# A two-layer graph network on 8 cores: one ring of PSUM banks, a new load and queue order, and attention weights kept in PSUM

## The chip, the cores and the metric

The kernel runs on the 8 cores of one Trainium2 chip, each with 16 of the 128 graphs, with no exchange between them. The metric is device time in microseconds of the slowest core. One core has TensorE (PE, matmuls), VectorE (DVE), ScalarE (ACT), GpSimd (POOL) and SyncE (SP, which issues DMAs). Each engine runs its own queue strictly in order and waits for others by semaphores; all waits and all orders here are written out by hand.

## The reference

```python
adj_tri = jnp.triu(adj, k=1); diag_mask = jnp.triu(adj, k=0) - adj_tri
h = x                                        # (128, 128, 384) fp32
for l in range(2):
    u_left = einsum('bih,bjh->bij', h, h @ W_left[l].T) / sqrt(384)
    u_right = einsum('bih,bjh->bij', h, h @ W_right[l].T) / sqrt(384)
    u = u_left * (adj_tri + diag_mask) + u_right * swapaxes(adj_tri, 1, 2)
    e = exp(u) * adj
    attention = e / (sum(e, axis=2) + 1e-10)
    ctx = attention @ (h @ W_lin[l].T + b_lin[l])
    h = relu((ctx - mean) / (std + 1e-3) * ln_a[l] + ln_b[l])
out = layernorm(x + h)
```

## The kernel before

**Units.** A core's 16 graphs are four quads of four graphs. A unit is one layer of one quad; the eight units run in the order (0,0) (0,1) (0,2) (1,0) (0,3) (1,1) (1,2) (1,3), as (layer, quad). The last unit works in halves and has orders of its own.

**Matmuls.** All products are made of three matmuls of high and low parts (`three_passes`, lines 410 to 413), so each fp32 operand is split: ScalarE copies the high part, another engine subtracts it for the low part. In a unit TensorE runs six groups `sides(u, k)` (nine matmuls of 512 columns each: h times W_left and W_right, three row blocks of each), four linear blocks `linear(u, b)` (nine of 384, one per graph: h W_lin), four score blocks `scores(u, b)` (nine of 256), and four contexts `context(u, b)` (three of 386), which run between the groups of the next unit, where `context_after` puts them. The order in a unit is groups, `linear` 0, scores, `linear` 1 to 3.

**Banks.** Groups rotate through three PSUM banks `ps_g`; even linear blocks go to `ps_h`, odd ones to a bank of `ps_g`; scores to `ps_u` (two banks, left scores in the first 128 words of each graph's 256, right ones in the second); contexts to `ps_c`. A group's bank is free when VectorE has made its low part (`sides_low`, L773), a linear block's when VectorE has added the bias into SBUF (`linear_sum`, L784).

**Softmax.** VectorE merges left and right scores in `ps_u` (`select_scores`, L803) and masks them into the SBUF tile `score` (`mask_scores`, L812); ScalarE takes the exponential in place (L621); VectorE multiplies by the adjacency (`attention`, L820); ScalarE copies the high half `p_hi` (L630), VectorE subtracts the low half `p_lo` (`attention_low`, L828).

**Norms.** ScalarE copies a context out (`take_context`, L642); VectorE makes the statistics, GpSimd the power (`deviation`, L1145). In layer 0 VectorE normalises (L881) and turns blocks of 32x32 (`turn_blocks`, L889), SP moves them by 16 DMAs (`move_blocks`, L363), and ScalarE applies scale, shift and relu (`relu_affine`, L578) as the next layer's input; `h_high` (L571) and GpSimd's `h_low` (L1129) split it. In layer 1 VectorE, ScalarE and GpSimd share scale, shift, residual and the final norm (L896 to L952, L1156, L1161).

**Queues around the change.** SP first loads W_left's and W_right's six blocks of layer 0 (512-byte pieces), the three chunks of x of quad 0, W_lin, the table `row_tab`, quad 0's masks, x of quad 1, `col_tab`, layer 1's weights, quad 1's masks. GpSimd makes the masks (`make_masks`, L1174 to L1179, three steps) in one queue with `h_low` and `linear_low` (L1134): those of quads 1 and 2 a unit ahead, that of quad 3 in unit 4, behind the first `h_low`. ScalarE splits the next input behind groups 3 to 5 where it is x, and behind group 4 and `linear_high` 0 where it is layer 1's.

## Time and profile before

| | us |
|---|---|
| median of 3 runs | 241.97 (240.86 to 242.0) |
| the profiled execution | 240.79 |
| its span, slowest core (7) | 238.7 |
| spans of the 8 cores | 236.3 to 238.7 |
| TensorE busy on core 7 | 212.1 |
| VectorE busy on core 7 | 164.9 |

The page and the answers below are of core 7 unless they name another. Times run from the span's start; a busy time of TensorE includes the overlap of pipelined matmuls, so starts of matmuls, not their lengths, show its pace. PE in a row is a matmul, SPq a DMA being issued.

### The profile page before, as it was taken

The page shows a single profiled execution, that of the slowest core. Times are in us where ns is not written, and L with a number is a line of the kernel's source. Part 1 is how long each engine was busy: PE and PEld are TensorE (multiplying, and loading weights), DVE is VectorE, ACT ScalarE, POOL GpSimd, SP SyncE. Part 2 cuts the span into 40 slices and gives each one's busy share as a digit, 9 for nine tenths or more (in the row PEclk, how much of TensorE's full clock was granted, in tenths as well). Part 3 has the DMA queues.
Part 4 walks back from the last instruction along what each step waited for, and adds up shares of the span by engine and source line. Part 5 has one row for each costly group of instructions (what it writes and reads, how often), then busy time and mean ns, then how long its engine had stood idle before and what let it go on. Part 6 is the DMA issues. An engine that isn't in the chain of part 4 may idle for free.

```text
span 238.7 us, 3313 instructions; the slowest of 8 cores (236.3 to 238.7 us)
## 1 busy us (share of the span) xinstructions
PE 212.1 (89%) x1168; PEld 185.8 (78%) x1168; DVE 164.9 (69%) x365; ACT 115.0 (48%) x209; POOL 110.2 (46%) x115
## 2 busy tenths in 40 slices
PE   7897978999899979999999899999799899999710
PEld 2486955899788968899788788898788899989600
DVE  2553782459643894449669995359669987999794
ACT  4463723450545615450646078263546278633652
POOL 2004099354310714053419775045328366597672
PEclk9999999999999999999999999999999999999985
DMA  5999820000124002330123003500120080300042
GB/s 126 258 337 294 280 90 2 0 3 1 40 77 151 0 0 77 73 118 0 49 70 104 1 0 120 146 0 0 43 67 24 1 246 22 132 0 3 0 165 99
DMA packets 13664, 19.22 MB, mean 81 GB/s; under 512 B 1744, under 2 KB 11728, under 8 KB 13648
## 3 DMA queue, kind: packets, MB, share of 16 engines
q1 hardware_dynamic: 13648, 19.01, 26.6%
q8 instruction: 9, 0.15, 0.3%
q14 instruction: 7, 0.06, 0.1%
HBM read 12.72 MB, written 3.15 MB: 66 GB/s over the span
## 4 chain that ended last, share of the span: by engine, by line
PE 38%; DVE 28%; POOL 9%; issue 8%; DMA 7%; ACT 4%; SPq 4%; POOLq 0%; DVEq 0%; ACTq 0%
PE ps_g L411 11%; PE ps_g L413 11%; PE ps_g L412 11%; DMA adj_nat<-adj_pair 7%; DVE y L881 4%; DVE den L860 3%; DVE z_t L889 2%; POOL sd L1145 2%; DVE stat_o L926 2%; DVE y L918 2%; DVE g_lo L773 2%; DVE y L896 2%; DVE y L904 2%; POOL h_lo L1129 2%; PE ps_c L411 2%
## 5 line engine op out<-in xcount | busy, mean ns | idle before, releaser
L773 DVE TENSOR_TENSOR g_lo<-ps_g,g_hi 128x512 fp32r<-128x512 f32 (+1 forms) x54 | 34.0, 629 | 47.6 <-ACT g_hi L602 47.5
L411 PE MATMUL ps_g<-h_hi,ws_hi 128*128 128x512 f32 (+1 forms) x144 | 52.9, 367 | 1.4 <-POOL h_lo L1129 1.4
L412 PE MATMUL ps_g<-h_lo,ws_hi 128*128 128x512 f32 (+1 forms) x144 | 52.6, 365 | 0.0
L413 PE MATMUL ps_g<-h_hi,ws_lo 128*128 128x512 f32 (+1 forms) x144 | 52.5, 365 | 0.0
L602 ACT ACTIVATE g_hi<-ps_g 128x512 fp32r<-128x512 f32 (+1 forms) x54 | 29.7, 550 | 43.2 <-PE ps_g L413 40.8
L1134 POOL TENSOR_TENSOR lin_lo<-lin,lin_hi 128x384 fp32r<-128x384 f32 x30 | 29.3, 989 | 37.4 <-ACT lin_hi L612 37.4
L1129 POOL TENSOR_TENSOR h_lo<-h,h_hi 128x512 fp32r<-128x512 f32 x21 | 28.4, 1359 | 34.8 <-ACT h_hi L571 34.8
L411 PEld LDWEIGHTS ps_g<-h_hi,ws_hi 128*128 128x128 f32 x144 | 27.1, 188 | 6.2 <-POOL h_lo L1129 2.6
L411 PE MATMUL ps_u<-g_hi,h_hi 128*128 128x256 f32 x96 | 27.4, 285 | 4.3 <-DVE g_lo L773 4.3
L413 PEld LDWEIGHTS ps_g<-h_hi,ws_lo 128*128 128x128 f32 x144 | 27.1, 188 | 4.6
L412 PEld LDWEIGHTS ps_g<-h_lo,ws_hi 128*128 128x128 f32 x144 | 27.1, 188 | 3.4
L412 PE MATMUL ps_u<-g_lo,h_hi 128*128 128x256 f32 x96 | 26.9, 280 | 0.0
L413 PE MATMUL ps_u<-g_hi,h_lo 128*128 128x256 f32 x96 | 26.8, 280 | 0.0
L612 ACT ACTIVATE lin_hi<-lin 128x384 fp32r<-128x384 f32 x31 | 15.7, 521 | 21.1 <-DVE lin L784 21.1
L411 PEld LDWEIGHTS ps_u<-g_hi,h_hi 128*128 128x128 f32 x96 | 18.1, 189 | 5.3 <-DVE g_lo L773 5.3
L411 PE MATMUL ps_g<-wl_hi,h_hi 128*128 128x384 f32 x42 | 14.8, 351 | 5.9 <-DVE lin L784 5.9
L621 ACT ACTIVATE score<-score 128x512 f32<-128x512 f32 (+2 forms) x10 | 5.4, 546 | 28.9 <-DVE score L812 28.9
L571 ACT ACTIVATE h_hi<-h 128x512 fp32r<-128x512 f32 x24 | 15.1, 631 | 6.7 <-DMA h<-x_t 6.1
L413 PE MATMUL ps_h<-wl_hi,h_lo 128*128 128x384 f32 x54 | 18.2, 337 | 0.0
L412 PE MATMUL ps_h<-wl_lo,h_hi 128*128 128x384 f32 x54 | 18.2, 337 | 0.0
L413 PEld LDWEIGHTS ps_u<-g_hi,h_lo 128*128 128x128 f32 x96 | 18.2, 190 | 0.0
L411 PE MATMUL ps_h<-wl_hi,h_hi 128*128 128x384 f32 x54 | 18.2, 337 | 0.0
(105 smaller groups left out, 446.0 us busy)
## 6 DMA issues: line engine op xcount, KB each, us to landing
h<-z_t SPq DMA_DIRECT2D x64, 48.0 KB, 1.9
h<-x_t SPq DMA_DIRECT2D x3, 768.0 KB, 8.4
x_res<-x_nat SPq DMA_DIRECT2D x3, 768.0 KB, 6.0
out<-y SPq DMA_DIRECT2D x3, 768.0 KB, 4.1
...
```

The lines of the kernel that those rows point to most:

```text
L411: pe.matmul(out_ap, a_hi, b_hi, start=first, stop=False)
L412: pe.matmul(out_ap, a_hi, b_lo, start=False, stop=False)
L413: return pe.matmul(out_ap, a_lo, b_hi, start=False, stop=last)
L571: nc.scalar.activation(split_chunk(h_hi, u, c), h32_chunk(u, c), ACT.Copy).then_inc(h_hi_done, 1)
L602: nc.scalar.activation(g_hi[:, m, bs.start:bs.stop, side * S:(side + 1) * S], group_bank(u, k, bs), ACT.Copy).then_inc(g_hi_done, 1)
L612: nc.scalar.activation(lin_hi[u % 2][:, b, 0:H], lin_sum(u, b), ACT.Copy).then_inc(lin_hi_done, 1)
L621: nc.scalar.activation(score[:, bs.start:bs.stop, :], score[:, bs.start:bs.stop, :], ACT.Exp, scale=INV_TEMPER).then_inc(exp_done, 1)
L773: nc.vector.tensor_tensor(g_lo[at], group_bank(u, k, bs), g_hi[at].bitcast(fp32), ALU.subtract).then_inc(g_lo_done, 1)
L860: nc.vector.scalar_tensor_tensor(den[n][:, part], sd[n][:, part], DDOF, eps_s[n][:, part], ALU.mult, ALU.add).then_inc(den_done, 1)
L881: nc.vector.tensor_scalar(y[n][:, b, 0:H], y[n][:, b, 0:H], mv[n][:, b, 0:1], k_ln[n][:, b:b + 1], ALU.subtract, ALU.mult).then_inc(z_done, 1)
L1129: nc.gpsimd.tensor_tensor(split_chunk(h_lo, u, c), h32_chunk(u, c), split_chunk(h_hi, u, c).bitcast(fp32), ALU.subtract).then_inc(h_lo_don ...
L1134: nc.gpsimd.tensor_tensor(lin_lo[u % 2][:, b, 0:H], lin32[:, b, :], lin_hi[u % 2][:, b, 0:H].bitcast(fp32), ALU.subtract).then_inc(lin_lo_ ...
```

## The change

Host arrays for x of quad 0, for layer 0's six side blocks and for all weights are laid out so that each load reads whole rows; two of the side blocks are issued from ScalarE's queue, the others from SP's, behind the x chunks; x of quad 1 goes ahead of the masks, the bias row of layer 0 is loaded by itself, and the rest of the tables goes to the end. Warm-up matmuls grow from 8 to 10, with three more behind each of the first two chunks of unit 0's first group.

Groups and linear blocks share one ring of four banks, `ps_r`, in the order in which they run; each waits for the reader of the block four places ahead of it. `linear` 1 runs ahead of the scores, `linear_high` 1 and `linear_sum` 1 move ahead accordingly. Contexts run one group later. ScalarE splits every next input behind groups 3 to 5. On GpSimd the masks of quads 1 and 2 are made at the start of their own unit, all three `h_low` and `linear_low` 0 and 1 go ahead of quad 3's mask.

The tile `score` is gone: masked scores, exponentials and full attention weights stay in the left words of `ps_u`, and a next use of `ps_u` waits for `attention_low` in place of `mask_scores`.

```diff
-    WARM_UP = 8
+    WARM_UP, WARM_BETWEEN = 10, 3
...
+    RING_ORDER = [("g", k) for k in range(NG)] + [("l", b) for b in range(QB)]
+    RING_ORDER_LAST = ([("g", k) for k in range(NG)] + [("l", 0), ("l", 1)] + [("g", k) for k in range(NG, NG + 4)]
+                       + [("l", 2)] + [("g", k) for k in range(NG + 4, 2 * NG)] + [("l", 3)])
...
+    def ring_order(u):
+        return RING_ORDER_LAST if u == LAST else RING_ORDER
+    def ring_place(u, kind, i):
+        return len(RING_ORDER) * u + ring_order(u).index((kind, i))
+    def ring_holder(place):
+        u = min(place // len(RING_ORDER), LAST)
+        return (u, *ring_order(u)[place - len(RING_ORDER) * u])
...
-        ks = [-1, -1, 1, 2] if u == LAST - 1 else [0, 1, 1, 2] if layer(u) == 1 else [0, 1, 2, NG - 1]
+        ks = [0, 0, 1, 2] if u == LAST - 1 else [1, 1, 2, 2] if layer(u) == 1 else [1, 2, 3, NG - 1]
...
-        score = sb("score", [P, QB, S])
...
-        ps_g = ctx.enter_context(nc.psum_tensor("ps_g", [P, GB, QB, S], fp32))
+        ps_r = ctx.enter_context(nc.psum_tensor("ps_r", [P, RING, QB, S], fp32))
         ps_u = ctx.enter_context(nc.psum_tensor("ps_u", [P, QB, 2 * S], fp32))
-        ps_h = ctx.enter_context(nc.psum_tensor("ps_h", [P, 512], fp32))
...
         def group_bank(u, k, bs):
-            return ps_g[:, (k + 1) % GB, bs.start:bs.stop, :]
+            return ps_r[:, ring_place(u, "g", k) % RING, bs.start:bs.stop, :]
...
-            if b % 2 and u != LAST:
-                return ps_g[:, NG % GB, :, :].rearrange("p b s -> p (b s)")[:, 0:H]
-            return ps_h[:, 0:H]
+            return ps_r[:, ring_place(u, "l", b) % RING, :, :].rearrange("p b s -> p (b s)")[:, 0:H]
...
+        def scores_of(u, bs):
+            slot = score_slot(u, bs.start)
+            return ps_u[:, slot:slot + len(bs), 0:S]
...
-                sp.dma_start(raw_w[side][:, :, m * P:(m + 1) * P],
-                             w_side[0, side].rearrange("(c p) n -> p c n", p=P)[:, :, m * P:(m + 1) * P]).then_inc(w0_loaded[j], 16)
+                sp.dma_start(w0_block(j), w0_blocks[j]).then_inc(w0_loaded[j], 16)
...
-                src = w_side[l, kind] if kind < 2 else w_lin_t[l]
-                sp.dma_start(raw_w[kind], src.rearrange("(c p) n -> p c n", p=P)).then_inc(w_loaded[l, kind], 16)
+                src = w1_side[kind] if kind < 2 else w_lin_t[l]
+                sp.dma_start(raw_w[kind], src.rearrange("p (c n) -> p c n", c=HC)).then_inc(w_loaded[l, kind], 16)
...
-            load_sides0(0)
             for c in range(HC):
-                sp.dma_start(h32[0][:, c, :], x_t[0, :, c * QS:(c + 1) * QS]).then_inc(x0_loaded[c], 16)
-            for j in range(1, NG):
+                sp.dma_start(h32[0][:, c, :], x0_t[c]).then_inc(x0_loaded[c], 16)
+            for j in range(W0_BY_ACT, NG):
                 load_sides0(j)
             load_weights(0, 2)
-            sp.dma_start(row_tab[:, :, :], rows).then_inc(tab_loaded, 16)
+            load_x(1)
             load_masks(0)
-            load_x(1)
-            sp.dma_start(col_tab[:, :, :], cols).then_inc(col_loaded, 16)
+            sp.dma_start(row_tab[:, 0, :], rows[:, 0, :]).then_inc(bias0_loaded, 16)
             for kind in range(3):
                 load_weights(1, kind)
             load_masks(1)
+            sp.dma_start(row_tab[:, 1:4, :], rows[:, 1:4, :]).then_inc(tab_loaded, 16)
+            sp.dma_start(col_tab[:, :, :], cols).then_inc(col_loaded, 16)
...
+            def wait_bank(u, kind, i):
+                place = ring_place(u, kind, i)
+                if place >= RING:
+                    v, held, j = ring_holder(place - RING)
+                    if held == "g":
+                        pe.wait_ge(g_lo_done, NG * v + j + 1)
+                    else:
+                        pe.wait_ge(lin_sum_done, QB * v + j + 1)
...
-                if k >= GB:
-                    pe.wait_ge(g_lo_done, NG * u + k - GB + 1)
-                elif k == NG % GB + GB - 1 and u >= 1:
-                    pe.wait_ge(lin_sum_done, QB * u)
+                wait_bank(u, "g", k)
...
+                        if k == 0 and c < HC - 1:
+                            keep_warm(WARM_BETWEEN)
...
-                if b == 0:
-                    if before(u, l) == 0:
-                        pe.wait_ge(w_lo_done, w_steps(l, 2))
-                    if u >= 1:
-                        pe.wait_ge(lin_sum_done, QB * (u - 1) + 3)
-                elif u == LAST:
-                    pe.wait_ge(lin_sum_done, QB * u + b)
-                elif b == 1:
-                    pe.wait_ge(g_lo_done, NG * (u + 1))
-                else:
-                    pe.wait_ge(lin_sum_done, QB * u + b - 1)
+                if b == 0 and before(u, l) == 0:
+                    pe.wait_ge(w_lo_done, w_steps(l, 2))
+                wait_bank(u, "l", b)
...
-                    pe.wait_ge(u_mul_done, u)
+                    pe.wait_ge(p_lo_done, u)
                 if chunks.start == 0 and score_slot(u, b) != b:
-                    pe.wait_ge(u_mul_done, soft_count(u, 0))
+                    pe.wait_ge(p_lo_done, soft_count(u, 0))
...
                     for b in context_after(u - 1, k):
                         context(u - 1, b)
                 linear(u, 0)
+                linear(u, 1)
                 for b in range(QB):
                     scores(u, b)
-                for b in range(1, QB):
-                    linear(u, b)
+                linear(u, 2)
+                linear(u, 3)
...
-                nc.scalar.activation(score[:, bs.start:bs.stop, :], score[:, bs.start:bs.stop, :], ACT.Exp,
+                nc.scalar.activation(scores_of(u, bs), scores_of(u, bs), ACT.Exp,
                                      scale=INV_TEMPER).then_inc(exp_done, 1)
...
-                nc.scalar.activation(p_hi[n][:, part, :], score[:, part, :], ACT.Copy).then_inc(p_hi_done, 1)
+                nc.scalar.activation(p_hi[n][:, part, :], scores_of(u, bs), ACT.Copy).then_inc(p_hi_done, 1)
...
+            for j in range(W0_BY_ACT):
+                act.dma_start(w0_block(j), w0_blocks[j]).then_inc(w0_loaded[j], 16)
             sides0_high(0)
...
+                    if k >= HC:
                         next_input(u + 1, k - HC)
-                    if is_unit(u + 1, 1) and k == NG - 2:
-                        next_input(u + 1, 0)
                 if u == 0:
                     for kind in range(3):
                         weights_high(1, kind)
                 linear_high(u, 0)
-                if is_unit(u + 1, 1):
-                    for c in range(1, HC):
-                        next_input(u + 1, c)
+                linear_high(u, 1)
                 exponentials(u, 0)
                 attention_high(u, 0)
-                linear_high(u, 1)
                 if is_unit(u - 1, 1):
                     output_norm(u - 1, range(QB if u < LAST - 1 else 1))
                 linear_high(u, 2)
...
-                    dve.wait_ge(tab_loaded, 16)
+                if b == 0 and before(u, layer(u)) == 0:
+                    dve.wait_ge(tab_loaded if layer(u) else bias0_loaded, 16)
                 if b == 0 and u >= 1:
...
-                nc.vector.tensor_tensor(score[:, bs.start:bs.stop, :], ps_u[:, sl, 0:S], mask, ALU.mult).then_inc(u_mul_done, 1)
+                nc.vector.tensor_tensor(scores_of(u, bs), scores_of(u, bs), mask, ALU.mult).then_inc(u_mul_done, 1)
...
-                nc.vector.tensor_tensor(score[:, part, :], score[:, part, :], adj_t, ALU.mult).then_inc(p_full_done, 1)
+                nc.vector.tensor_tensor(scores_of(u, bs), scores_of(u, bs), adj_t, ALU.mult).then_inc(p_full_done, 1)
...
-                nc.vector.tensor_tensor(p_lo[n][:, part, :], score[:, part, :], p_hi[n][:, part, :].bitcast(fp32),
+                nc.vector.tensor_tensor(p_lo[n][:, part, :], scores_of(u, bs), p_hi[n][:, part, :].bitcast(fp32),
                                         ALU.subtract).then_inc(p_lo_done, 1)
...
+                linear_sum(u, 1)
+                if is_unit(v, 0):
                     turn_blocks(v, range(QB - 1))
...
-                linear_sum(u, 1)
...
-                if is_unit(u + 1, 0) and quad(u + 1) < NM:
-                    make_masks(quad(u + 1))
+                if u >= 1 and is_unit(u, 0) and quad(u) < NM:
+                    make_masks(quad(u))
...
                 h_low(u + 1, 0)
-                if is_unit(u + 1, 0):
-                    h_low(u + 1, 1)
+                h_low(u + 1, 1)
                 if is_unit(u - 1, 0):
                     deviation(u - 1, 0)
+                h_low(u + 1, 2)
+                linear_low(u, 0)
+                linear_low(u, 1)
                 if is_unit(u, 0) and quad(u) >= NM:
                     make_masks(quad(u))
-                if is_unit(u + 1, 1):
-                    linear_low(u, 0)
-                    h_low(u + 1, 1)
                 if is_unit(u - 1, 1):
                     output_rstd(u - 1, 0)
-                if u == LAST - 1:
-                    linear_low(u, 1)
-                h_low(u + 1, 2)
-                if is_unit(u + 1, 0):
-                    linear_low(u, 0)
-                for b in range(2 if u == LAST - 1 else 1, QB):
+                for b in range(2, QB):
                     linear_low(u, b)
```

## Rows read from the trace of the kernel before

**Rows 1.** The page, part 1: busy time, share of the span, instructions.

```profile
PE 212.1 (89%) x1168; PEld 185.8 (78%) x1168; DVE 164.9 (69%) x365; ACT 115.0 (48%) x209; POOL 110.2 (46%) x115
```

**Rows 2.** Waits of PE: engine, line, releaser: total us, times, longest us.

```profile
PE ps_g L411 <- DVE lin L784: 5.9, 6, 1.7
```

**Rows 3.** The chain that ended last, its first 40 us: start, us, what.

```profile
22.40 7.00 DMA adj_nat<-adj_pair
...
33.13 4.64 POOL h_lo L1129 x3
```

**Rows 4.** Timeline, PE and ACT, start: start us, us, instruction, [idle before].

```profile
12.16 0.39 PE L438 MATMUL ps_g<-h_hi,ws_hi 128*128 128x512 f32 x1
...
21.85 0.63 ACT L571 ACTIVATE h_hi<-h 128x512 fp32r<-128x512 f32 x1 [3.71 <-DMA h<-x_t]
...
21.98 0.28 PE L411 MATMUL ps_u<-g_hi,h_hi 128*128 128x256 f32 x1
...
39.48 0.39 PE L411 MATMUL ps_g<-h_hi,ws_hi 128*128 128x512 f32 x1
```

**Rows 5.** Timeline, PE: first matmul of unit 3, of its l2, of unit 6.

```profile
89.87 0.40 PE L411 MATMUL ps_g<-h_hi,ws_hi 128*128 128x512 f32 x1
...
111.83 0.34 PE L411 MATMUL ps_h<-wl_hi,h_hi 128*128 128x384 f32 x1
...
170.07 0.39 PE L411 MATMUL ps_g<-h_hi,ws_hi 128*128 128x512 f32 x1
```

**Rows 6.** Stretches: length, busy us of PE PEld DVE ACT POOL, PEclk, DMA, GB/s.

```profile
6.00:30.00 24.00, 21.25 (x108) 17.22 (x108) 13.21 (x18) 13.36 (x21) 3.06 (x4) 1.00 0.94 291
...
198.00:231.00 33.00, 28.04 (x200) 26.36 (x199) 29.56 (x92) 19.28 (x43) 23.21 (x27) 1.00 0.10 36
```

**Rows 7.** Timeline, unit 2: PE's context behind the last group, VectorE's attention_low.

```profile
76.86 0.34 PE L411 MATMUL ps_c<-lin_hi,p_hi 128*128 128x386 f32 x1
...
90.02 0.69 DVE L828 TENSOR_TENSOR p_lo<-score,p_hi 128x512 fp32r<-128x512 f32 x1 [0.83 <-ACT p_hi L630]
```

**Rows 8.** Timeline, unit 4: masks of quad 3, linear_low 0 (POOL), mask_scores (DVE).

```profile
131.96 0.96 POOL L1174 TENSOR_SCALAR_AFFINE_SELECT adj_nat<-adj_nat 128x512 f32<-128x512 f32 x1
...
133.91 1.69 POOL L1179 TENSOR_TENSOR masks<-masks,adj_nat 128x512 f32<-128x512 f32 x1
137.66 1.02 POOL L1134 TENSOR_TENSOR lin_lo<-lin,lin_hi 128x384 fp32r<-128x384 f32 x1 [2.05 <-ACT lin_hi L612]
...
140.08 0.65 DVE L812 TENSOR_TENSOR score<-ps_u,masks 128x512 f32<-128x512 f32 x1
```

**Rows 9.** Timeline, unit 6, PE's fifth group and DVE behind it.

```profile
180.50 0.40 PE L411 MATMUL ps_g<-h_hi,ws_hi 128*128 128x512 f32 x1
...
185.45 1.17 DVE L918 SCALAR_TENSOR_TENSOR y<-y,x_res 128x384 f32<-128x384 f32 x1
186.54 0.60 DVE L904 SCALAR_TENSOR_TENSOR y<-y,k_ln,row_tab 128x384 f32<-128x384 f32 x1
```

**Rows 10.** Timeline, SP: the moves of a transposed quad, in units 5 and 6.

```profile
169.48 10.12 SPq L363 DMA_DIRECT2D h<-z_t  x15
```

**Rows 11.** The page, part 6: DMA issues, KB each, median us to landing.

```profile
h<-z_t SPq DMA_DIRECT2D x64, 48.0 KB, 1.9
```

**Rows 12.** Groups by line and shape: xcount | busy us, mean ns | idle before.

```profile
L773 DVE TENSOR_TENSOR g_lo<-ps_g,g_hi 128x512 fp32r<-128x512 f32 x42 | 29.0, 690 | 46.8 <-ACT g_hi L602 46.8
...
L602 ACT ACTIVATE g_hi<-ps_g 128x512 fp32r<-128x512 f32 x42 | 25.1, 598 | 38.6 <-PE ps_g L413 36.3 <-PE ps_g L444 2.0
```

**Rows 13.** The tile score: xcount, ns min/median/max, first and last start us, forms.

```profile
L630 ACT ACTIVATE p_hi<-score x10: 298/633/635, 33.7 to 225.5; 128x512 fp32r<-128x512 f32 x7, 128x128 fp32r<-128x128 f32 x2, 128x256 fp32r<-128x256 f32 x1
...
L828 DVE TENSOR_TENSOR p_lo<-score,p_hi x10: 287/692/996, 34.4 to 225.9; 128x512 fp32r<-128x512 f32 x7, 128x128 fp32r<-128x128 f32 x2, 128x256 fp32r<-128x256 f32 x1
```

**Rows 14.** Timeline of core 3, PE, its second and third groups of unit 0.

```profile
11.18 0.63 PE L438 MATMUL ps_g<-h_hi,ws_hi 128*128 128x512 f32 x1
...
13.86 0.40 PE L438 MATMUL ps_g<-h_hi,ws_hi 128*128 128x512 f32 x1
```

39 lines of the change are left out of this document (21 added, 18 removed).

## The prediction

> **What bounds the kernel now.** I read the page first: TensorE is busy 89% of the span, VectorE 69%, the others under half [rows 1]. So the question is when TensorE stands still. Its waits come next: 5.9 us, six times, for `linear_sum` on VectorE [rows 2]. A linear block's bank is free only when VectorE has added the bias, and VectorE does that late, among the steps of the softmax chain. The chain of waits shows a second cause in its first 40 us [rows 3]: it passes through the load of quad 1's masks and then through GpSimd's three `h_low`, which stand behind that mask's steps. ScalarE meanwhile sat idle 3.71 us for unit 1's input, with the high parts of the last groups queued behind it [rows 4].
>
> What a TensorE without stalls would need is read from two stretches. From group 2 of unit 0 to its first score are four groups and one linear block, 9.82 us [rows 4]: at equal time per column 2.07 us for a group (nine matmuls of 512 columns), 1.55 for a linear block, 1.03 for a block of scores, 0.52 for a context. Unit 3 runs from its first group to `l2` in 111.83 - 89.87 = 21.96 us [rows 5], by these prices 21.7, so without a stall; with its two last linear blocks a unit is 25.1 us.
>
> **The change part by part.** The sum is made against the profiled execution, 240.79 us with a span of 238.7; the median of the three runs is 1.2 us above it.
>
> *Start and unit 0.* Unit 1's input is loaded ahead of the masks and tables, whole rows replace short pieces, and mask 1 leaves GpSimd's queue ahead of `h_low` for the start of unit 1. On SP's queue x moves past 1.3 MB (0.52 of masks, 0.79 of rows, by their shapes); at 291 KB per us, which the loads had from 6 to 30 us [rows 6], it lands some 4 us earlier, which covers ScalarE's 3.71. `h_low` then waits for mask 0 alone, so the 7.00 us load of mask 1 and its steps leave the path. Under these covers TensorE runs from group 2 to the second group of unit 1 in 9.82 + `l1` 1.57 + scores 4.12 + two linear blocks 3.14 + a group 2.07 = 20.7 us. Before it took 39.48 - 12.16 = 27.3 us [rows 4], of which 0.5 is a context that now comes later: gain 6.1. Ahead of group 2, weight block 1 no longer queues behind three chunks of x, while six more warm-up matmuls stand between the chunks; between 0 and 2 us, and I take 0.65, near the low end, since the chunks of x keep their size and order. If this cover fails (weights of layer 1 landing 3 us late), unit 0's softmax chain moves back and still ends before its first context is asked for, at about 34 us.
>
> *Ring of four banks, `l1` ahead of the scores.* Linear blocks 2 and 3 now wait for the low parts of groups 4 and 5, long done, not for `linear_sum`. From 39.48 to unit 3 at 89.87 are 50.4 us [rows 4, 5] against 22.5 and 25.1 without stalls: gain 2.8. From unit 3 to unit 6 are 80.2 us [rows 5] against 75.3: gain 4.9. `l1` in front also puts 1.57 us between the last group and the scores, which covers their wait for the last low part. What is late next: the first context, now behind the second group of the next unit, needs `attention_low`, and the third group there needs `linear_sum` 2. From the end of a unit's last group TensorE takes 0.5 + 6.3 + 4.2 + 4.1 = 15.2 us to that context. VectorE's normalise, transposes and softmax chain ended 13.85 us behind the last group in unit 2 (76.86 to 90.71 [rows 7]), and `linear_sum` 1 now stands ahead of the chain instead of in it. That leaves more than 1 us of slack; I take no stall.
>
> *GpSimd's order.* In unit 4 the mask of quad 3 moves behind `h_low` 1 and 2 and `linear_low` 0 and 1. `linear_low` 0 began at 137.66 and took 1.02 [rows 8]; with the second the mask would begin at 139.7 and take the 3.64 us that it took (131.96 to 135.60), or less, since VectorE then stands waiting instead of running beside it. `mask_scores`, ready at 140.08, waits on VectorE with the whole softmax chain behind it, 1.5 to 3.2 us. The slack ahead of unit 5's first context leaves 0 to 1.5 of it to TensorE; I take 0.4, nearer the low end, as the mask's steps run alone. In unit 6 two `h_low` move into the time of VectorE's `affine` and `add_residual`: beside GpSimd such an instruction took 1.17 us, right behind it 0.60 [rows 9]. Two are hit, about 0.8 us with what queues behind them, and `linear_sum` 1 adds its half microsecond ahead of the chain. From there to the end VectorE is the bound, busy 29.56 of 33 us [rows 6], so this is on the path. ScalarE and GpSimd, which wait for VectorE there too, take back a part: 0.85 us lost, between 0 and 2.
>
> *Scale and shift on ScalarE one group earlier.* `relu_affine` now starts behind group 3 and waits, in ScalarE's queue, for 16 moves of transposed blocks, with two more `sides_high` behind it. In unit 6 the moves were issued until 179.60 [rows 10] and land 1.9 us later [rows 11], 181.5, when group 3 ended at 180.50 [rows 9]. TensorE now arrives about 2 us sooner against VectorE's transposes, and these come about 1.4 sooner: ScalarE waits about 1 us, in units 2 and 6 alone. Four banks and VectorE's own backlog cover it: price 0; if the moves land 2 us later still, 1.3.
>
> *PSUM in place of the tile.* From PSUM ScalarE took 598 ns and VectorE 690 for 128x512 [rows 12], from the tile 633 and 692 in the median [rows 13]: at most 0.05 us per read either way. No row shows ScalarE writing PSUM; between minus and plus 0.1 us each, and I take 0. The next unit's scores now wait for `attention_low` instead of `mask_scores`, far ahead by the 15 us above. `attention_low` once took 996 ns [rows 13], beside GpSimd's `h_low` in unit 0 [rows 3]. The Trainium skill (SBUF — State Buffer, Who interferes with whom) says that a VectorE instruction with two inputs in SBUF and a GpSimd one that reads SBUF shut each other out, and that one with a single SBUF input is left alone. By it the chain of unit 0 would gain 0.3 us, all of it under slack. The Trainium skill (VectorE: DVE Perf Modes, The TRN2 errata) gives VectorE a larger fixed cost for a PSUM source, 120 cycles against 58, which speaks against this change. Rows 12 and 13 don't show it; by it some 0.2 us more would be lost in the last two units.
>
> *The slowest core.* Core 3's matmuls took 0.63 us each in its second group, and its group 2 began at 13.86 [rows 14], 1.7 us after core 7's. Today the loads hide that; later the last core to start is the last to end. Warm matmuls between the chunks speak for half of it: 0.8 us lost.
>
> *Sum.* 6.1 + 0.65 + 2.8 + 4.9 - 0.4 - 0.85 - 0.8 = 12.4 us: a span of 226.3, a profiled run of 228.4. Half of the 1.2 us between that run and the median goes on top: **229.0 us**.
>
> **The rivals.** *VectorE takes over.* If its chain up to `attention_low` is 2 to 3 us longer than I count, first contexts and third groups wait instead, and most of the 7.7 us of units 1 to 5 comes back there: 235.8 us. For it: VectorE ends late in every unit; against: it is busy only 69%. *The loads stay the bound.* If order and whole rows bring x and the weights no earlier, some 4 us of unit 0's gain are lost: 233 us. For it: the loads filled the first 30 us, and the rows of x keep their length, so that part may do nothing; against: fewer bytes stand ahead. *More than that.* If the start gives 2 us, unit 6 loses nothing and the cores agree, 225.5. *Slower.* Reading and writing PSUM in place, in steps of 128 out of 256 words, stretches four links of each unit's chain (`exponentials`, `attention`, both halves). The slack of some 1.6 us a unit is gone from 0.4 us a link, and from 0.8 us the gain turns into a loss; at 0.85 the eight units lose 8 x (3.4 - 1.6) = 14 us: 243 us. Nothing in rows 12 and 13 points there.
>
> **How the numbers follow.** Forecast 0.69 (its own range 226.5 to 231.5), VectorE 0.12, loads 0.08, more 0.08, slower 0.03. The range for 8 in 10 reaches from the open costs' low end, 225.5, to 234.0, which takes in the loads and the upper ends of mask, tail and start, and leaves out most of VectorE's case and the slower one. A measurement of this kernel can tell about 0.5% (1.2 us) from no change. Faster by more have all cases but the last, less a little for two coming together: 0.95; within 0.02; slower 0.03.
>
> **What would show it.** In the changed kernel TensorE's waits for `linear_sum` should be gone, unit 1's second group should start near 32 us, and units 2 to 5 should stand 25.1 to 25.6 us apart. VectorE should wait 1.5 to 3 us for GpSimd's mask in unit 4. From the fifth group of unit 6 to the end of the span, 238.7 - 180.5 = 58.2 us now, it should be 58 to 60. I am wrong if contexts wait for `attention_low` in every unit, if instructions on `ps_u` of 128x512 take over 0.9 us, or if unit 1's second group starts after 36 us.

## The result and the profile after

The changed kernel took 228.23 us (median of four runs, 227.42 to 229.04) against 241.91 for the kernel before: ratio 0.944, interval 0.939 to 0.950. The forecast was 229.0 us in a range of 225.5 to 234.0. The profiled execution took 227.42 us with a span of 225.7; the forecast was 228.4 and 226.3.

The page of the changed kernel, part 1 (busy time, share of the span, instructions), answers to [rows 1]:

```profile
PE 209.5 (93%) x1176; PEld 186.3 (83%) x1176; DVE 163.3 (72%) x365; ACT 112.6 (50%) x209; POOL 110.8 (49%) x115
```

TensorE is busy 93% of the span in place of 89%; but for eight more warm-up matmuls its work is the same, and the span is 13 us shorter. Its waits (engine, line, releaser: total us, times, longest us) answer to [rows 2]:

```profile
PE ps_c L448 <- DVE warm L970: 1.3, 1, 1.3
PE ps_c L531 <- issue: 1.1, 2, 0.7
PE ps_u L432 <- DVE g_lo L794: 1.0, 1, 1.0
PE ps_c L432 <- ACT y L665: 0.7, 1, 0.7
PE ps_r L468 <- ACT h_hi L594: 0.6, 1, 0.6
```

No wait for `linear_sum` (`DVE lin`) is left. What remains is the start (L448, L468), the last unit (L531, the first score behind L794, the context copy L665) and a context of unit 4, below. The chain of waits no longer passes through masks or `h_low` [rows 3]; its first pieces (start, us, what) are one chunk of x, then TensorE's own instructions up to unit 6:

```profile
1.25 6.00 DMA h<-x_t
7.27 0.64 ACT h_hi L594
7.96 0.51 PE ps_r L468
```

The timeline of PE on core 7, again the slowest, at the places of [rows 4], [rows 5] and [rows 9] (group 2 of unit 0, second group of unit 1, first of units 3 and 6, fifth of unit 6), and unit 4's first context:

```profile
12.44 0.39 PE L468 MATMUL ps_r<-h_hi,ws_hi 128*128 128x512 f32 x1
...
33.06 0.39 PE L432 MATMUL ps_r<-h_hi,ws_hi 128*128 128x512 f32 x1
...
80.84 0.39 PE L432 MATMUL ps_r<-h_hi,ws_hi 128*128 128x512 f32 x1
...
135.53 0.41 PE L432 MATMUL ps_c<-lin_hi,p_hi 128*128 128x386 f32 x1 [0.24 <-issue]
...
156.43 0.39 PE L432 MATMUL ps_r<-h_hi,ws_hi 128*128 128x512 f32 x1
...
166.86 0.40 PE L432 MATMUL ps_r<-h_hi,ws_hi 128*128 128x512 f32 x1
```

By these starts the 13.0 us came like this: up to the second group of unit 1 6.42 (39.48 to 33.06), from there to unit 3 2.61 (50.39 to 47.78), to unit 6 4.61 (80.20 to 75.59), and from unit 6 to the end 0.64 lost (68.63 to 69.27). One context of 0.5 us, which ran ahead of unit 1's second group, now runs behind it; like for like the first two are 5.9 and 3.1.

VectorE in units 4 and 6, core 7: `mask_scores` of unit 4, and the two `affine` steps of unit 6:

```profile
131.89 0.70 DVE L828 TENSOR_TENSOR ps_u<-ps_u,masks 128x512 f32<-128x512 f32 x1 [1.56 <-POOL masks L1195]
...
172.68 1.65 DVE L919 SCALAR_TENSOR_TENSOR y<-y,k_ln,row_tab 128x384 f32<-128x384 f32 x1
...
174.85 1.04 DVE L919 SCALAR_TENSOR_TENSOR y<-y,k_ln,row_tab 128x384 f32<-128x384 f32 x1
```

The instructions on `ps_u` by line and shape (count, busy us, mean ns, idle before), which answer to [rows 13]:

```profile
L835 DVE TENSOR_TENSOR ps_u<-ps_u,masks 128x512 f32<-128x512 f32 x7 | 4.9, 700 | 2.5 <-ACT ps_u L644 2.5
L843 DVE TENSOR_TENSOR p_lo<-ps_u,p_hi 128x512 fp32r<-128x512 f32 x7 | 4.8, 692 | 5.2 <-ACT p_hi L653 5.2
L653 ACT ACTIVATE p_hi<-ps_u 128x512 fp32r<-128x512 f32 x7 | 4.2, 598 | 5.7 <-DVE ps_u L835 5.7
L644 ACT ACTIVATE ps_u<-ps_u 128x512 f32<-128x512 f32 x7 | 4.1, 582 | 21.8 <-DVE ps_u L828 21.8
```

VectorE's two steps take 700 and 692 ns in the mean, where they took 696 and 734 from the tile. The extremes of 889 and 996 ns are gone, but not by PSUM: with the tile back in the new order (e1_tile) the same two steps take 693 and 692. ScalarE takes 582 and 598 in place of 632 and 634.

### The profile page after: what moved, and what is told of

It is laid out like the page before. It is cut to its first block, busy times and chain, and to the rows that moved or that the text cites. A ratio compares the mean times of both kernels' runs of the same rounds, so it can differ in the third digit from the quotient of the medians.

```text
span 225.7 us, 3337 instructions; the slowest of 8 cores (225.1 to 225.7 us)
## 1 busy us (share of the span) xinstructions
PE 209.5 (93%) x1176; PEld 186.3 (83%) x1176; DVE 163.3 (72%) x365; ACT 112.6 (50%) x209; POOL 110.8 (49%) x115
## 4 chain that ended last, share of the span: by engine, by line
PE 72%; DVE 14%; ACT 4%; issue 3%; DMA 3%; POOL 2%; POOLq 0%; SPq 0%; DVEq 0%; ACTq 0%
PE ps_r L434 16%; PE ps_r L433 16%; PE ps_r L432 16%; PE ps_u L432 4%; PE ps_u L434 4%; PE ps_u L433 4%; DMA h<-x_t 3%; PE ps_c L432 2%; PE ps_c L434 2%; PE ps_c L433 2%; DVE y L919 2%; PE ps_r L474 2%; PE ps_r L468 2%; PE ps_r L471 2%; DVE y L933 2%
## 5 line engine op out<-in xcount | busy, mean ns | idle before, releaser
L794 DVE TENSOR_TENSOR g_lo<-ps_r,g_hi 128x512 fp32r<-128x512 f32 (+1 forms) x54 | 33.5, 627 | 33.6 <-ACT g_hi L625 33.4
L434 PE MATMUL ps_r<-h_hi,ws_lo 128*128 128x512 f32 (+1 forms) x144 | 52.6, 365 | 0.0
L433 PE MATMUL ps_r<-h_lo,ws_hi 128*128 128x512 f32 (+1 forms) x144 | 52.6, 365 | 0.0
L432 PE MATMUL ps_r<-h_hi,ws_hi 128*128 128x512 f32 (+1 forms) x144 | 52.4, 364 | 0.0
L625 ACT ACTIVATE g_hi<-ps_r 128x512 fp32r<-128x512 f32 (+1 forms) x54 | 29.3, 548 | 27.4 <-PE ps_r L434 21.7
L434 PE MATMUL ps_r<-wl_hi,h_lo 128*128 128x384 f32 x96 | 32.3, 336 | 0.0
L433 PE MATMUL ps_r<-wl_lo,h_hi 128*128 128x384 f32 x96 | 32.3, 336 | 0.0
L432 PE MATMUL ps_r<-wl_hi,h_hi 128*128 128x384 f32 x96 | 32.3, 336 | 0.0
L432 PEld LDWEIGHTS ps_r<-h_hi,ws_hi 128*128 128x128 f32 x144 | 27.1, 188 | 3.7
L433 PEld LDWEIGHTS ps_r<-h_lo,ws_hi 128*128 128x128 f32 x144 | 27.1, 188 | 3.6
```

What stands on the lines that cost most here:

```text
L432: pe.matmul(out_ap, a_hi, b_hi, start=first, stop=False)
L433: pe.matmul(out_ap, a_hi, b_lo, start=False, stop=False)
L434: return pe.matmul(out_ap, a_lo, b_hi, start=False, stop=last)
L625: nc.scalar.activation(g_hi[:, m, bs.start:bs.stop, side * S:(side + 1) * S], group_bank(u, k, bs), ACT.Copy).then_inc(g_hi_done, 1)
L794: nc.vector.tensor_tensor(g_lo[at], group_bank(u, k, bs), g_hi[at].bitcast(fp32), ALU.subtract).then_inc(g_lo_done, 1)
```

## The experiments

Each run changes the changed kernel (e11_start the kernel of e3_gpsimd). A time is the ratio to the kernel before in the same series, times that kernel's median there (240.6 to 240.8). Where the time differs by tenths, stages tell more: in the changed kernel most of them agree on all eight cores within a few hundredths (u1 within 0.3, u5 and u6:4 within 0.2), while the beginning of group 2 differs by up to 2.5 us from core to core and run to run. The stages below are medians over the eight cores of one profiled execution each, taken from the starts of matmuls in the timeline: the beginning of group 2 (first and last core), from there to the second group of unit 1, on to the second groups of units 2 to 5, to the fifth group of unit 6, to the seventh of unit 7, to the last context, to the end. In the kernel before and in e8_contexts a unit's first context falls one stage earlier (0.5 us of it is the context itself).

```
              ratio [interval]        us     group 2 begins   u1    u2    u3    u4    u5    u6:4  u7:6  u7:c3 end
before                                240.6  12.1 to 13.9     25.66 26.01 27.01 25.98 27.11 34.87 29.94 16.32 11.65
a0_changed    0.948 [0.946, 0.951]    228.2  11.5 to 14.0     20.63 24.96 24.89 24.96 25.18 33.80 30.92 15.99 11.62
e1_tile       0.951 [0.948, 0.953]    228.7  11.6 to 14.1     20.63 24.96 24.89 24.96 25.18 33.86 30.97 16.32 11.64
e2_warm       0.951 [0.948, 0.954]    228.8  12.3 to 14.6     20.87 24.96 24.89 24.96 25.34 33.65 30.92 15.99 11.66
e3_gpsimd     0.943 [0.941, 0.946]    227.0  11.7 to 13.9     20.63 24.96 24.89 24.96 25.27 33.31 29.59 16.00 11.63
e4_loads      0.949 [0.945, 0.953]    228.3  11.9 to 14.0     20.67 24.96 24.89 24.96 25.20 33.79 30.92 16.00 11.64
e5_mask1      0.965 [0.962, 0.969]    232.2  11.9 to 14.3     23.32 24.96 24.89 24.96 25.20 33.79 30.91 16.00 11.64
e6_rows       0.956 [0.953, 0.960]    230.0  12.3 to 15.9     20.67 24.96 24.89 24.96 25.27 33.73 30.92 16.00 11.64
e7_l1         0.959 [0.955, 0.963]    230.7  11.6 to 14.1     20.63 25.19 25.09 25.17 26.79 33.60 30.43 16.00 11.65
e8_contexts   0.978 [0.975, 0.981]    235.5  11.9 to 13.9     22.84 25.08 26.41 25.21 27.75 34.05 31.01 16.01 11.78
e9_ring3      0.988 [0.983, 0.992]    237.8  12.0 to 14.1     22.32 25.56 26.48 25.67 28.20 34.17 30.92 16.00 11.64
e10_slack     0.976 [0.971, 0.980]    234.9  11.8 to 12.8     20.63 25.59 25.03 27.25 25.73 33.78 33.37 16.00 11.65
e11_start     0.940 [0.937, 0.942]    226.2  12.2 to 13.1     20.67 24.96 24.89 24.96 25.27 33.32 29.60 16.00 11.68
```

**a0_changed**, the changed kernel unaltered.

> The changed kernel itself, unaltered, beside the three runs below, whose differences are under one per cent. Every theory says 228.2 us (227.4 to 229.0) and a span of 225.7.

Measured: 228.2. In its profiled execution core 2 ended last (227.0), and it had begun group 2 last. The timeline of PE at the start, core 2 and then core 3, the earliest (x3 is three warm-up matmuls behind each other):

```profile
6.49 0.77 PE L468 MATMUL ps_r<-h_hi,ws_hi 128*128 128x512 f32 x1 [0.78 <-ACT h_hi L594]
...
7.91 1.50 PE L448 MATMUL ps_c<-warm 128*128 128x512 bf16 x3
```

```profile
5.52 0.47 PE L468 MATMUL ps_r<-h_hi,ws_hi 128*128 128x512 f32 x1 [0.50 <-ACT h_hi L594]
...
6.50 0.82 PE L448 MATMUL ps_c<-warm 128*128 128x512 bf16 x3
```

The same three warm-up matmuls are busy 1.50 us on the late core and 0.82 on the early one: the late data (1 us) and the lower pace add up. The ten warm-up matmuls ahead of them took 4.45 us on the late core and 3.76 on the early one, so the late core's pace had not risen before its idle time either.

**e1_tile**, the tile back:

```diff
-                nc.vector.tensor_tensor(scores_of(u, bs), scores_of(u, bs), mask, ALU.mult).then_inc(u_mul_done, 1)
+                nc.vector.tensor_tensor(score[:, bs.start:bs.stop, :], scores_of(u, bs), mask, ALU.mult).then_inc(u_mul_done, 1)
...
-                nc.scalar.activation(scores_of(u, bs), scores_of(u, bs), ACT.Exp,
+                nc.scalar.activation(score[:, bs.start:bs.stop, :], score[:, bs.start:bs.stop, :], ACT.Exp,
...
-                    pe.wait_ge(p_lo_done, u)
+                    pe.wait_ge(u_mul_done, u)
```

> The changed kernel with the SBUF tile back for masked scores, exponentials and full attention weights, and with the waits of the scores on mask_scores again. Theory (the PSUM part is worth nothing): ScalarE took 582 and 598 ns on ps_u against 632 and 633 on the tile, VectorE 699 and 700 against 672 and 649, which is 0.0 us for a chain of four; VectorE's worst cases beside GpSimd, 889 and 996 ns on the tile, fall where slack covers them. So 228.2, within 0.5 us of a0_changed. Rival one (the tile shuts VectorE and GpSimd out of each other): the chains of unit 0 and unit 6 are longer by some 0.3 us, the last one up to the end, 0.3 to 0.6 us slower. Rival two (reading PSUM costs VectorE more): 0.2 to 0.5 us faster than a0_changed.

Measured: 228.7; the intervals of the two ratios overlap, the stages don't. Up to unit 5 they agree to 0.01 us; from the seventh group of unit 7 to the last context the tile takes 16.32, as the kernel before, and PSUM 15.99, on every core within 0.02. So PSUM is worth 0.33 us there (and 0.1 ahead of it), and nothing elsewhere. The small pieces of the last unit by line and shape, core 7, first of e1_tile, then of a0_changed:

```profile
L836 DVE TENSOR_TENSOR score<-score,masks 128x128 f32<-128x128 f32 x2 | 0.7, 384 | 0.2 <-ACT score L645 0.2
L645 ACT ACTIVATE score<-score 128x128 f32<-128x128 f32 x2 | 0.5, 305 | 1.3 <-DVE score L829 1.3
L654 ACT ACTIVATE p_hi<-score 128x128 fp32r<-128x128 f32 x2 | 0.5, 303 | 0.4 <-DVE score L836 0.4
```

```profile
L835 DVE TENSOR_TENSOR ps_u<-ps_u,masks 128x128 f32<-128x128 f32 x2 | 0.5, 296 | 0.1
L653 ACT ACTIVATE p_hi<-ps_u 128x128 fp32r<-128x128 f32 x2 | 0.5, 278 | 0.2 <-DVE ps_u L835 0.2
L644 ACT ACTIVATE ps_u<-ps_u 128x128 f32<-128x128 f32 x2 | 0.5, 262 | 1.3 <-DVE ps_u L828 1.3
```

Here the chain has nothing beside it, so each link counts: ScalarE's two are 43 and 25 ns shorter a piece on PSUM, VectorE's `attention` 88 in the mean (with both inputs in SBUF one of the two pieces ran beside a GpSimd instruction).

**e2_warm**, less warm-up, and none between the chunks:

```diff
-    WARM_UP, WARM_BETWEEN = 10, 3
+    WARM_UP, WARM_BETWEEN = 8, 0
```

> The changed kernel with 8 warm-up matmuls in place of 10 and none between the chunks of unit 0's first group. Theory (they hold the clock until the first group): some cores fall back to half the clock in the first group or two, as in the kernel before, where group 2 began between 12.1 and 13.9 us; the last core then begins group 2 near 13.5 us in place of 12.6, and the slowest core's span grows by 0.8 to 1.0: 229.1 us. Rival (they only stand in the way, 0.5 us behind the second chunk): all cores begin group 2 0.3 to 0.5 us earlier: 227.8.

Measured: 228.8. The last core begins group 2 at 14.6 in place of 14.0, but the intervals overlap and the start of a single execution varies as much, so that a cost in time is not shown. What the theory says of the clock is shown: between 8 and 12 us six of the eight cores (all but 3 and 6) were granted 0.50 for a part of the time, in a0_changed none. The stretch on core 7 (length, busy us of PE PEld DVE ACT POOL, granted clock, DMA share, GB/s), of e2_warm and then of a0_changed:

```profile
8.00:12.00 4.00, 4.00 (x10) 2.59 (x11) 2.71 (x5) 2.47 (x5) 0.00 (x0) 0.62 1.01 302
```

```profile
8.00:12.00 4.00, 4.00 (x17) 2.28 (x16) 2.60 (x5) 2.47 (x5) 0.00 (x0) 1.00 0.99 294
```

**e3_gpsimd**, two moves on GpSimd:

```diff
                 h_low(u + 1, 0)
-                h_low(u + 1, 1)
+                if u < LAST - 1:
+                    h_low(u + 1, 1)
...
-                linear_low(u, 0)
-                linear_low(u, 1)
                 if is_unit(u, 0) and quad(u) >= NM:
                     make_masks(quad(u))
+                linear_low(u, 0)
+                linear_low(u, 1)
+                if u == LAST - 1:
+                    h_low(u + 1, 1)
+                    h_low(u + 1, 2)
```

> The changed kernel with two moves in GpSimd's queue: in unit 4 the mask of quad 3 goes ahead of linear_low 0 and 1, behind h_low 2, and in unit 6 h_low 1 and 2 go behind linear_low 0 and 1. Theory (both are prices that the change pays): in unit 4 GpSimd stands idle 2.5 us ahead of linear_low 0, so the mask is ready about 2 us earlier, VectorE's wait of 1.56 us for it goes, and the stall of 0.4 us ahead of unit 4's first context with it; in unit 6 VectorE's two affine steps, 1.65 and 1.04 us beside h_low, return to 0.60 each, 1.5 us, of which half or more reaches the end. Together 226.7 to 227.4. Rival (in unit 6 the late h_low stops the first group of unit 7, or ScalarE and GpSimd are the bound there): only the 0.4 us, 227.8, or slower than a0_changed.

Measured: 227.0, 1.2 us under a0_changed; the two intervals touch, so the stages decide. Its timeline, core 7: the mask's last step in unit 4 and `mask_scores`, then unit 6's `affine`:

```profile
126.20 1.48 POOL L1195 TENSOR_TENSOR masks<-masks,adj_nat 128x512 f32<-128x512 f32 x1
...
130.74 0.67 DVE L828 TENSOR_TENSOR ps_u<-ps_u,masks 128x512 f32<-128x512 f32 x1
...
171.65 0.61 DVE L919 SCALAR_TENSOR_TENSOR y<-y,k_ln,row_tab 128x384 f32<-128x384 f32 x1
...
172.78 0.60 DVE L919 SCALAR_TENSOR_TENSOR y<-y,k_ln,row_tab 128x384 f32<-128x384 f32 x1
```

`mask_scores` waits no more, and the stage with unit 4's contexts is 0.49 us shorter (33.80 to 33.31); together with the stage ahead of it, which is a little longer, 0.40 (58.99 to 58.59). `affine` is back at 0.6 us, and the tail 1.33 us shorter (30.92 to 29.59): nearly all of the 1.48 us that VectorE gets back. Both theories hold.

**e4_loads**, the order of the loads undone:

```diff
+            sp.dma_start(row_tab[:, 0, :], rows[:, 0, :]).then_inc(bias0_loaded, 16)
+            sp.dma_start(row_tab[:, 1:4, :], rows[:, 1:4, :]).then_inc(tab_loaded, 16)
+            load_masks(0)
             load_x(1)
-            load_masks(0)
-            sp.dma_start(row_tab[:, 0, :], rows[:, 0, :]).then_inc(bias0_loaded, 16)
+            sp.dma_start(col_tab[:, :, :], cols).then_inc(col_loaded, 16)
...
-            sp.dma_start(row_tab[:, 1:4, :], rows[:, 1:4, :]).then_inc(tab_loaded, 16)
-            sp.dma_start(col_tab[:, :, :], cols).then_inc(col_loaded, 16)
```

> The changed kernel with the order of the loads as before: x of quad 1 behind the tables and the masks of quad 0, on the same contiguous arrays. By the bytes x of quad 1 then lands 1.3 MB at 291 KB per us, 4.5 us, later: near 20.9 us in place of 16.4. The prediction's view (the earlier landing is what ends ScalarE's 3.71 us of waiting, and 4 us of unit 0's gain hang on it): group 2 to the second group of unit 1 takes 24 us in place of 20.6, 232 us. Theory now, from the trace of the changed kernel: ScalarE would wait 2.6 us and make the high part of group 5 at 23.1, VectorE its low part at 23.8; with linear 0 and 1 ahead of the scores that part is asked for only at 24.5, so nothing or 0.3 us is lost: 228.3 to 228.6.

Measured: 228.3, all stages as in a0_changed. On core 6 ScalarE waited for x of quad 1, from 18.3 to 20.34 (timeline, ACT):

```profile
20.34 0.63 ACT L594 ACTIVATE h_hi<-h 128x512 fp32r<-128x512 f32 x1 [2.04 <-DMA h<-x_t]
```

and yet this core took 20.86 us from group 2 to the second group of unit 1, 0.2 above the median. By the prediction's view it would have been 24. What covers such a wait may be the two linear blocks between the last group and the scores; that is argued, as no run made x late and took them away. The wait of 3.71 us in the kernel before did not come back in full: with the old order alone x still lands earlier than it did there.

**e5_mask1**, masks a unit ahead:

```diff
-                if u >= 1 and is_unit(u, 0) and quad(u) < NM:
-                    make_masks(quad(u))
+                if is_unit(u + 1, 0) and quad(u + 1) < NM:
+                    make_masks(quad(u + 1))
```

> The changed kernel with the masks of quads 1 and 2 made a unit ahead again, in front of h_low. Theory: mask 1 lands at 27.1 us, GpSimd is through with it at 29.6, and the three h_low end at 31.1, 32.6 and 34.0 where the first group of unit 1 asks for them from 31.0 on: 2.5 to 3 us lost between group 2 and the second group of unit 1, nothing in unit 1: 231.0. Rival (GpSimd's order is worth nothing once the loads come early): 228.3.

Measured: 232.2. The one stage that changes is 2.7 us longer (20.63 to 23.32 in the median, 22.8 to 24.6 by core); the time grows by 4.0, as the slowest core counts. GpSimd waits for the mask's load and brings `h_low` late (timeline, core 7):

```profile
26.37 0.88 POOL L1190 TENSOR_SCALAR_AFFINE_SELECT adj_nat<-adj_nat 128x512 f32<-128x512 f32 x1 [5.72 <-DMA adj_nat<-adj_pair]
...
30.28 3.76 POOL L1145 TENSOR_TENSOR h_lo<-h,h_hi 128x512 fp32r<-128x512 f32 x3
```

**e6_rows**, short pieces:

```diff
-                sp.dma_start(w0_block(j), w0_blocks[j]).then_inc(w0_loaded[j], 16)
+                sp.dma_start(w0_block(j).rearrange("p (c n) -> p c n", c=HC), w0_source(j)).then_inc(w0_loaded[j], 16)
...
-                src = w1_side[kind] if kind < 2 else w_lin_t[l]
+                src = w_side[l, kind] if kind < 2 else w_lin_t[l]
```

> The changed kernel with the host arrays of before (side blocks in pieces of 512 bytes, weights of layer 1 and W_lin in pieces of 1,536), in the new order of the loads. Theory (the order counts, the rows hardly): the first weight blocks land later and group 2 begins 0.3 to 1 us later on the slowest core, the rest as it was: 228.5 to 229.2. Rival (whole rows are what made the loads early): the loads take 10% longer or more, weights of layer 1 land 2 us later and 2 us or more are lost: 230.5 or above.

Measured: 230.0, between the two. Everything behind group 2 is unchanged, so the later loads lose nothing; but group 2 begins at 13.0 in the median in place of 12.6, and at 15.9 on the last core. The theory had the place right and the price (0.3 to 1) too low: the slowest core pays 1.8.

**e7_l1**, linear 1 behind the scores:

```diff
                 linear(u, 0)
-                linear(u, 1)
                 for b in range(QB):
                     scores(u, b)
+                linear(u, 1)
```

> The changed kernel with linear 1 behind the scores again, its linear_high and linear_sum back in the softmax chain and its linear_low behind the mask of quad 3; the ring of four banks stays. Theory (the ring ends the waits for linear_sum; linear 1 in front covers only the wait of the first score for the last low part): units 1, 2, 3 and 5 as they were; in unit 4 the first score waits 1.2 us again, of which 0.4 comes back ahead of the first context; in unit 6 0.9 us, which VectorE's own backlog hides: 0.6 to 1.2 us slower than the changed kernel, 229.1. Rival one (linear 1 in front is what ends the waits): linear 2 and 3 wait in every unit, 4 us or more slower. Rival two (it is worth nothing): 228.2.

Measured: 230.7, 2.5 us slower; by stages 1.66. Its waits of PE, core 7:

```profile
PE ps_u L432 <- DVE g_lo L794: 3.9, 3, 1.4
```

Not one is for `linear_sum`: the ring ended those. The scores' wait for the last low part is back, 1.6 us in the stage of unit 4. The tail is 0.49 us shorter (30.92 to 30.43), about the half microsecond that the prediction gave to `linear_sum` 1 ahead of the chain. Not foreseen: units 1 to 3 are each 0.2 us longer without any wait, mostly as their scores' matmuls come 118 ns apart in place of 113.

**e8_contexts**, the first contexts of each unit one group earlier:

```diff
-        ks = [0, 0, 1, 2] if u == LAST - 1 else [1, 1, 2, 2] if layer(u) == 1 else [1, 2, 3, NG - 1]
+        ks = [-1, -1, 1, 2] if u == LAST - 1 else [0, 1, 1, 2] if layer(u) == 1 else [0, 1, 2, NG - 1]
```

> The changed kernel with the contexts at their old places, one group of the next unit earlier. In the trace of the changed kernel the first context of unit u is asked for this long after attention_low ends: 0.6 us in unit 0, 2.1, 1.0, 2.0, none in unit 4, 2.1 in unit 5. Theory (VectorE's chain ends just in time, and the later place is what makes it so): 2.07 us earlier the first contexts wait 1.4 us, 0, 1.1, 0.1, 2.1 more in unit 4 and 0: 4 to 5 us by unit 6, all of it to the end: 232.5 to 233.5. Rival (VectorE has slack to spare, the ring alone did it): 228.3, within 0.5 us.

Measured: 235.5, 7.3 us slower, against 4 to 5 expected. The pattern is as expected: 1.7 us in unit 0 (the stage u1, less the context itself), 1.5 in unit 2 (u3), and 0.1 and 0.25 in units 1 and 3. Units 4 and 5 have to be taken together (u5 and u6:4), since a0_changed pays its own wait of unit 4 one stage later: 60.8 us in place of 59.0 on cores 3, 6 and 7, and 62.3 on the five others. On all eight TensorE stood idle 2.1 to 2.3 us ahead of unit 4's first context, and on those five the granted clock then fell to 0.50. The stretch on core 4 and then on core 3 (columns as above):

```profile
138.00:144.00 6.00, 4.72 (x15) 3.93 (x16) 2.78 (x5) 4.76 (x10) 1.83 (x2) 0.72 0.40 108
```

```profile
138.00:144.00 6.00, 5.12 (x24) 4.42 (x25) 3.83 (x7) 4.92 (x10) 1.84 (x2) 1.00 0.48 121
```

So the later place of the contexts is worth 5.8 to 6.7 us from group 2 to the end on the cores that kept their clock, and 7.2 to 8.5 on the others.

**e9_ring3**, three banks:

```diff
-    RING = 4
+    RING = 3
```

> The changed kernel with a ring of three banks in place of four, one bank of PSUM left unused; all orders stay. Each block then waits for the reader of the block three places ahead, so the second group of a unit waits for linear_sum 2 of the unit before, which VectorE makes behind attention_low. Theory (the fourth bank ends the waits for linear_sum): the second groups wait 1.9 us, 0.5, 1.5, 0.5, 2.8 and 0.5 in units 1 to 6, by the ends of linear_sum 2 in the changed kernel's trace, less the 0.4 of unit 4's first context: 7 us, 235.4. Rival (the order of linear 1 and the contexts did it, three banks are enough): 228.3.

Measured: 237.8. The waits of PE, core 7; the first of them on core 1 and on core 3 (timeline, PE); and the stretches of core 1 behind it (columns as above):

```profile
PE ps_r L432 <- DVE lin L805: 5.8, 6, 2.7
```

```profile
34.99 0.50 PE L432 MATMUL ps_r<-h_hi,ws_hi 128*128 128x512 f32 x1 [2.10 <-DVE lin L805]
```

```profile
34.94 0.50 PE L432 MATMUL ps_r<-h_hi,ws_hi 128*128 128x512 f32 x1 [2.05 <-DVE lin L805]
```

```profile
33.20:36.00 2.80, 1.01 (x4) 0.87 (x5) 1.62 (x3) 1.58 (x4) 0.43 (x1) 0.99 0.00 0
36.00:38.00 2.00, 2.00 (x6) 1.50 (x5) 0.69 (x1) 0.44 (x1) 2.00 (x4) 0.50 0.00 0
38.00:40.00 2.00, 2.00 (x9) 1.77 (x8) 0.72 (x2) 1.09 (x2) 1.88 (x3) 0.67 0.00 0
40.00:42.00 2.00, 2.00 (x11) 1.74 (x10) 0.53 (x1) 0.45 (x1) 0.00 (x0) 1.00 0.41 116
```

The six waits for `linear_sum` of [rows 2] are back with their sum (5.8 us, then 5.9): the fourth bank is what ends them. On top of it core 1, which stood idle 2.10 us before the second group of unit 1, got the lower of the clock's two levels from 36 to about 39.3 us (0.67 in the next stretch) and took 27.1 us where the others took 25.5; core 3, idle 2.05 us at the same place, kept the higher one. Before the second group of unit 5 all cores stood 2.5 to 2.7 us, and the clock fell on cores 1, 3 and 4. By stages the median core lost 8.1 us in place of 7. The rest of what the time lies above the expected 235.4 is such cores: in the profiled execution these three ended at 234.8 to 236.2 us, the others at 233.1 to 234.2.

**e10_slack**, VectorE 1.5 us later in each chain:

```diff
+                if u < LAST:
+                    for r in range(2):
+                        nc.vector.copy_predicated(ps_u[:, sl, 0:S], use_right[:, bs.start:bs.stop, :],
+                                                  ps_u[:, sl, S:2 * S]).then_inc(extra_done, 1)
+                        dve.wait_ge(extra_done, 2 * u + r + 1)
```

> The changed kernel with two more copies of select_scores ahead of the real one in units 0 to 6, each 0.6 us of VectorE in front of mask_scores; the result is the same, as the copy writes the same words again. Theory (slack of 0.6, 2.1, 1.0, 2.0 us in units 0 to 3, the wait for the mask in unit 4, 2.1 in unit 5, none in unit 6): of 1.3 us a unit 0.7 is lost in unit 0, 0.3 in unit 2, nothing in 1, 3, 4 and 5, and 1.2 in unit 6: 2.2 us, 230.4. Rival one (VectorE is the bound in every unit): 7 times 1.3, 9 us, 237. Rival two (slack everywhere but at the end): 1.2 us, 229.4.

Measured: 234.9, between the theory's 230.4 and the 237 of VectorE as the bound. The copies moved `mask_scores` by 1.47 us, and the stages say where it goes: unit 0's first context (u2) 0.63, as expected; unit 1's (u3) 0.14; unit 2's (u4) 2.29 in place of 0.3; unit 3's (u5) 0.55; the tail 2.45 in place of 1.2. In unit 2 the loss has a second route. ScalarE's waits in unit 2 (window 60 to 90, core 7), of e10_slack and then of the changed kernel:

```profile
ACT h L602 <- DMA h<-z_t: 3.2, 1, 3.2
```

```profile
ACT h L601 <- DMA h<-z_t: 1.3, 1, 1.3
```

The late chain of unit 1 turns quad 0's last blocks later, their moves land later, and ScalarE, waiting for them, holds the high parts of the last two groups, VectorE's normalise and unit 2's whole chain.

**e11_start**, more warm-up on top of e3_gpsimd:

```diff
-    WARM_UP, WARM_BETWEEN = 10, 3
+    WARM_UP, WARM_BETWEEN = 16, 3
```

> The kernel of e3_gpsimd with 16 warm-up matmuls in place of 10. In the runs so far the core that ends last is the one whose group 2 began last (13.8 to 14.1 us against 11.5 to 12.6 on the others): its first weight block lands 1 us later, TensorE stands idle over 1 us behind the warm-up, and the matmuls of its first two chunks then come 0.43 to 0.55 us apart. Theory (the idle time costs the pace): warm-up until 6.4 us bridges the gap, the slowest core begins group 2 near 12.8 us, the fast ones lose up to 0.4 us that don't count: 225.8 to 226.3 us, 0.7 to 1.2 under e3_gpsimd. Rival (the late loads alone hold the slow core): the same as e3_gpsimd, 227.0, or slower by up to 0.5 us.

Measured: 226.2 (0.940, interval 0.937 to 0.942), 0.8 under e3_gpsimd, whose interval (0.941 to 0.946) still overlaps it a little. Group 2 begins between 12.2 and 13.1 us on all cores (11.7 to 13.9 in e3_gpsimd), and the four runs lie within 0.4 us (226.2 to 226.58). Spans of the cores:

```profile
core 0: 223.5 us, clock 0.986
...
core 3: 224.7 us, clock 0.979
```

This version beats both kernels: 6.0% under the one before, 0.9% under the changed one (their intervals don't meet).

## Why the prediction was right, and where not

*The start, 0.65 gained; the slowest core, 0.8 lost.* Neither term shows on core 7. Its group 2 began 0.28 us later than before (12.44 against 12.16), so unit 1's second group began at 33.06 and not near 32; over the eight cores the median went from 12.9 to 12.3. (In the kernel before, SP loaded weight block 0, then the three chunks of x, then blocks 1 to 5, not all six blocks first.) And in the profiled execution all cores ended within 0.6 us, so nothing was lost to a slowest one. The two terms together were put at -0.15 and came out at -0.28; that both missed and nearly cancel is luck. In other runs the loss is there: in the six of a0_changed the slowest core stands 0.4 to 2.3 us behind the median one, in those profiled by its start, and the median run of the changed kernel lies 0.8 us above the profiled one. The range rests on such draws more than on any cost.

*Unit 0, 6.1 gained.* From group 2 to the second group of unit 1 the forecast was 20.7 us and the trace shows 20.62, and ScalarE no longer waits for x of quad 1. But the step that puts the gain down to x of quad 1 landing ahead of the masks failed: e4_loads undoes that order and loses nothing, even where ScalarE waits 2.04 us again. The mask on GpSimd holds 2.7 us of it (e5_mask1). Without the fourth bank 1.7 us come back in this stage (e9_ring3), without the later contexts 1.7 (e8_contexts), without `linear` 1 in front nothing (e7_l1). That the blocks between the groups and the scores would cover a late x is argued. The 6.1 are also those of core 7, which had most to gain: before the change the stage took 27.3 us there and 25.7 in the median of the cores.

*Ring, linear 1, contexts, 2.8 and 4.9 gained less 0.4.* Measured 2.61 (3.1 on the forecast's count, which books the moved context to unit 0) and 4.61, and units 2 to 5 stand 24.9 to 25.3 us apart (forecast 25.1 to 25.6). Each part is needed: without the fourth bank 8 us come back over the whole kernel, without the later contexts over 7 (a part of both by the clock), without `linear` 1 in front 1.7 to 2.5. These are not shares of one sum: behind unit 0 the bank taken away alone costs some 6.3 us and the later contexts 4.1 to 4.7 on cores that kept their clock, together more than the 7.2 that came in. `mask_scores` of unit 4 waited 1.56 us (forecast 1.5 to 3.2), and e3_gpsimd puts TensorE's part at 0.40 (0.4).

*The tail, 0.85 lost.* Measured 0.64, and 58.8 us from the fifth group of unit 6 to the end (forecast 58 to 60). By stages it is 0.98 lost up to the seventh group of unit 7 (29.94 to 30.92) and 0.33 gained behind it, by PSUM, which the forecast had at nothing. In the loss the size of one term was wrong: GpSimd's `h_low` beside `affine` costs 1.33 (e3_gpsimd); it was put at 0.8 by a row of 1.17 us, but the two instructions took 1.65 and 1.04. `linear_sum` 1 ahead of the chain fits its half microsecond (0.49 in e7_l1). The two come to more than 0.98; what takes the rest back is not shown. `affine` reads two operands from SBUF; the Trainium skill (SBUF — State Buffer, Who interferes with whom) says that such an instruction and a GpSimd one that reads SBUF shut each other out, and 1.65 us beside `h_low` against 0.61 without agree.

*PSUM in place of the tile, 0.* It is worth 0.3 to 0.4 us, all in the last unit. The step took differences of at most 0.05 us a read for nothing, as they cancel at 128x512 and lie under slack; in the last chain, in pieces of 128x128 with no cover, ScalarE's saving and the undisturbed `attention` remain. The Trainium skill (VectorE: DVE Perf Modes, The TRN2 errata) gives ScalarE 172 cycles of fixed cost from PSUM against 224 from SBUF, beside VectorE's 120 against 58: ScalarE's half agrees in sign (262 ns against 305), VectorE's does not show (`attention_low` 286 ns against 288). At 128x512 no link was slowed by more than some 10 ns (`mask_scores` 695 against 686, `attention` 700 against 693), so the case of a slower kernel had no ground.

*Scale and shift a group earlier, 0.* ScalarE waited 1.3 us in unit 2, as forecast, and not in unit 6. Its price is nothing here, but e10_slack shows that the cover is thin.

*Slack of 1.6 us a unit.* This step of the rivals' price failed. (The 15.2 us behind it add up to 15.1.) By it a chain 1.47 us longer would lose nothing; e10_slack lost 6 us. Slack was taken from the first context alone, as one size for all units. In the changed kernel it is 0.6 us in unit 0, 1.0 in unit 2, none in unit 4 and none at the end, and in unit 2 the moved blocks run out first. So the rival in which VectorE takes over lay within 1.5 us a unit of what was built.
